# Edge scores: the one-hot matrix is compared on VectorE, transposed on TensorE and copied by ScalarE, in place of a comparison against a broadcast row of indices

**Trace summary.** The page is one execution under the profiler, slowest core; times in us unless marked ns, Lnnn a source line. Parts: engine busy times, 40 slices in busy tenths (PEclk is TensorE's granted clock), DMA queues, the critical chain, the costliest instruction groups (busy, mean ns, idle before and its releaser), DMA issues. The chain is left out here.

```text
span 4365.8 us, 65842 instructions
## 1 busy us (share of the span) xinstructions
PE 3193.2 (73%) x12792; PEld 2363.1 (54%) x12793; DVE 2177.5 (50%) x3911; ACT 1156.2 (26%) x2798; POOL 957.4 (22%) x1148
## 2 busy tenths in 40 slices
PE   4655555636667644999997989899968876655979
PEld 3532333324445333577775777777756645644568
DVE  6354555566663385111114555555558848953222
ACT  1000000006663411233332000000039824443312
POOL 1255555521110000000001444444420000000013
PEclk9755555559999775899998999999989998877989
DMA  1688888845550000000002555555530000003234
GB/s 59 203 253 255 254 260 259 269 147 159 160 159 29 17 0 16 7 7 14 7 7 91 163 160 163 163 163 166 166 100 0 0 17 0 0 0 127 96 105 142
DMA packets 249607, 476.76 MB, mean 109 GB/s; under 512 B 33482, under 2 KB 139794, under 8 KB 248138
## 3 DMA queue, kind: packets, MB, share of 16 engines
q1 hardware_dynamic: 158602, 257.21, 19.2%
q0 software_dynamic: 60416, 190.96, 14.2%
q10 hardware_dynamic: 30528, 27.80, 2.5%
HBM read 387.57 MB, written 89.26 MB: 109 GB/s over the span
## 5 line engine op out<-in xcount | busy, mean ns | idle before, releaser
L463 PE MATMUL bank<-scores_k,scores_hotT 128*128 x848 | 413.1, 639 | 356.0 <-issue 199.9
L1362 POOL DMA_INDIRECT conv_h<-table_h,conv_ix x424 | 409.6, 966 | 1108.1 <-ACT conv_ix L1353 1001.4
L1413 PE MATMUL bank<-conv_w,conv_eT 128*128 128x256 f32 x2532 | 584.1, 381 | 0.0
L463 PEld LDWEIGHTS bank<-scores_k,scores_hotT 128*128 128x128 f32 x848 | 238.1, 310 | 530.7 <-issue 495.3
L1413 PEld LDWEIGHTS bank<-conv_w,conv_eT 128*128 128x128 f32 x2532 | 483.8, 191 | 66.7
L448 POOL DMA_INDIRECT scores_qv<-table_qv,scores_ix x424 | 403.2, 951 | 504.4 <-issue 289.7
L824 PE MATMUL bank<-attend_pv,attend_hot 128*128 128x260 f32 x848 | 237.6, 404 | 118.9 <-POOL attend_pv L767 79.1
L1312 DVE SCALAR_TENSOR_TENSOR x<-bank,soft_w,x 128x256 f32 x200 | 96.8, 484 | 442.7 <-PE bank L1246 442.7
L1420 PE MATMUL bank<-conv_msg,conv_hot 128*128 128x256 f32 x848 | 229.3, 393 | 85.1 <-DVE conv_msg L1387 85.1
L1274 ACT ACTIVATE soft_h<-bank,soft_bi,soft_sc 128x320 f32<-128x320 f32 x320 | 197.7, 618 | 339.3 <-PE bank L1239 339.3
L1353 ACT ACTIVATE conv_ix<-src 128x2 int32 x212 | 43.2, 204 | 829.9 <-DVE conv_msg L1387 634.4
(11 more groups left out here) (416 smaller groups left out, 5333.2 us busy)
## 6 DMA issues: line engine op xcount, KB each, us to landing
conv_eT<-in_edges SPq DMA_DIRECT2D x212, 384.0 KB
edge_v<-scores_qv SPq DMA_DIRECT2D x212, 256.0 KB
attend_v<-edge_v SPq DMA_DIRECT2D x212, 256.0 KB, 2.7
scores_to<-in_dst_line ACTq DMA_DIRECT2D x212, 128.0 KB
hidden_rows<-rows SPq DMA_DIRECT2D x25, 512.0 KB, 4.1
top_wd<-in_top_wd SPq DMA_DIRECT2D x8, 1024.0 KB, 12.1
scores_qv<-table_qv,scores_ix POOLq DMA_INDIRECT x424
conv_h<-table_h,conv_ix POOLq DMA_INDIRECT x424
```

The source lines that it names most:

```text
L463: mm = nc.tensor.matmul(banks[u][:, g * F:(g + 1) * F], hotT[:, u, g * P:(g + 1) * P], k[:, bass.ds(t, 1), :].rearrange("p t f -> p (t f)" ...
L1362: nc.gpsimd.indirect_dma_start(out=h[:, u, g, :], out_offset=None, in_=m.d_h, in_offset=bass.IndirectOffsetOnAxis(ap=ix[:, u * G + g:u * G ...
L1413: mm = nc.tensor.matmul(banks[u][:, g * F:(g + 1) * F], eT[:, u, g, c], w[:, c], start=c == 0, stop=c == EC - 1)
```

**Old kernel.**

- median of 3 runs: 4365.43 us (4362.69 to 4369.79)
- the profiled execution: its own time, its span: 4367.52 us, 4365.8 us
- mean granted TensorE clock: 0.845
- busy: TensorE, its weight loads, VectorE, ScalarE, GpSimd: 73%, 54%, 50%, 26%, 22%

**Computes.**

```python
q = (feat @ Wq.T + bq).reshape(n, H, D)
k = (feat @ Wk.T + bk).reshape(n, H, D)
...
e = jnp.einsum('ehd,ehd->eh', q[src], k[dst]) * scale
```

**Change tried.** VectorE compares the node numbers (along the row) with the destination index of each partition's edge, so that edges lie on the partitions (`hot`); this is done three steps ahead of the product. TensorE transposes the two 128x128 blocks into one of four PSUM banks that the stage did not use before, two steps ahead of the multiplication in its program, and ScalarE copies the result to `hotT`. The broadcast load goes away. ScalarE makes the index of step s+3 after the copy of step s.

```diff
--- before.py
+++ after.py
@@ -397,14 +397,13 @@
         k = st.sb("k", [P, NT, F])
         ix = st.sb("ix", [P, UN * G], I32)
         qv = st.sb("qv", [P, UN, G, 2 * F])
-        to = st.sb("to", [P, UN, G * P], I32)
+        hot = st.sb("hot", [P, UN, G, P])
         hotT = st.sb("hotT", [P, UN, G * P])
         qk = st.sb("qk", [P, 2, G * F])
         dot = st.sb("dot", [P, 2, G, HEADS])
-        freed, reduced, index, hots, k_made, scored = (
-            st.sem(x) for x in ("freed", "reduced", "index", "hots", "k_made", "scored"))
+        freed, reduced, index, hots, turned, copied, k_made, scored = (
+            st.sem(x) for x in ("freed", "reduced", "index", "hots", "turned", "copied", "k_made", "scored"))
         k_loaded, gathers, seen = st.sem("k_loaded"), st.sem("gathers"), st.sem("seen")
-        arrived = [st.sem(f"arrived{u}") for u in range(UN)]
         stored = [st.sem(f"stored{u}") for u in range(UN)]
         gathered = [st.gather_sem(f"gathered{g}") for g in range(UN * G)]
         with nc.Block() as block:
@@ -428,14 +427,31 @@
             @block.scalar
             def _(act):
                 act.sem_inc(freed, UN)
-                with act.Fori(0, rounds_of(act, m)) as r:
+
+                def index_of(r, u):
+                    t, i = step_at(act, m, r * UN + u)
+                    act.wait_ge(freed, r * UN + (u + 1))
+                    nc.scalar.activation(ix[:, u * G:(u + 1) * G], m.src[:, bass.ds(i, G)], ACT.Copy).then_inc(index, 1)
+
+                def copy(r, u):
+                    act.wait_ge(turned, r * UN + (u + 1 + UN))
+                    act.wait_ge(k_made, r * UN + (u + 1))
+                    nc.scalar.activation(hotT[:, u], banks[UN + u][:, 0:G * P], ACT.Copy).then_inc(copied, 1)
+                last = last_round(act, m)
+                for u in range(3):
+                    t, i = step_at(act, m, u)
+                    nc.scalar.activation(ix[:, u * G:(u + 1) * G], m.src[:, bass.ds(i, G)], ACT.Copy).then_inc(index, 1)
+                with act.Fori(0, last) as r:
                     for u in range(UN):
-                        s = act.snap(r * UN + u)
-                        t, i = step_at(act, m, s)
-                        act.wait_ge(hots, s + 1)
-                        act.dma_start(to[:, u], a["dst_line"][0:1, bass.ds(i * P, G * P)].to_broadcast([P, G * P])).then_inc(arrived[u], 16)
-                        act.wait_ge(freed, s + 1)
-                        nc.scalar.activation(ix[:, u * G:(u + 1) * G], m.src[:, bass.ds(i, G)], ACT.Copy).then_inc(index, 1)
+                        copy(r, u)
+                        if u + 3 < UN:
+                            index_of(r, u + 3)
+                        else:
+                            index_of(r + 1, u + 3 - UN)
+                for u in range(UN):
+                    copy(last, u)
+                    if u + 3 < UN:
+                        index_of(last, u + 3)
 
             @block.gpsimd
             def _(pool):
@@ -453,30 +469,57 @@
             @block.tensor
             def _(pe):
                 pe.wait_ge(k_loaded, 16)
-                with pe.Fori(0, rounds_of(pe, m)) as r:
+
+                def turn(r, u):
+                    pe.wait_ge(hots, r * UN + (u + 1))
+                    pe.wait_ge(copied, r * UN + (u + 1))
+                    for g in range(G):
+                        tr = nc.tensor.transpose(banks[UN + u][:, g * P:(g + 1) * P], hot[:, u, g], m.ident[:])
+                    tr.then_inc(turned, 1)
+
+                def spread(r, u):
+                    t, i = step_at(pe, m, r * UN + u)
+                    pe.wait_ge(copied, r * UN + (u + 1 + UN))
+                    pe.wait_ge(freed, r * UN + (u + 1))
+                    for g in range(G):
+                        mm = nc.tensor.matmul(banks[u][:, g * F:(g + 1) * F], hotT[:, u, g * P:(g + 1) * P],
+                                              k[:, bass.ds(t, 1), :].rearrange("p t f -> p (t f)"), start=True, stop=True)
+                    mm.then_inc(k_made, 1)
+                last = last_round(pe, m)
+                for u in range(2):
+                    pe.wait_ge(hots, u + 1)
+                    for g in range(G):
+                        tr = nc.tensor.transpose(banks[UN + u][:, g * P:(g + 1) * P], hot[:, u, g], m.ident[:])
+                    tr.then_inc(turned, 1)
+                with pe.Fori(0, last) as r:
                     for u in range(UN):
-                        s = pe.snap(r * UN + u)
-                        t, i = step_at(pe, m, s)
-                        pe.wait_ge(hots, s + (1 + UN))
-                        pe.wait_ge(freed, s + 1)
-                        for g in range(G):
-                            mm = nc.tensor.matmul(banks[u][:, g * F:(g + 1) * F], hotT[:, u, g * P:(g + 1) * P],
-                                                  k[:, bass.ds(t, 1), :].rearrange("p t f -> p (t f)"), start=True, stop=True)
-                        mm.then_inc(k_made, 1)
+                        if u + 2 < UN:
+                            turn(r, u + 2)
+                        else:
+                            turn(r + 1, u + 2 - UN)
+                        spread(r, u)
+                for u in range(UN):
+                    if u + 2 < UN:
+                        turn(last, u + 2)
+                    spread(last, u)
 
             @block.vector
             def _(dve):
-                dve.sem_inc(hots, UN)
+                dve.sem_inc(turned, UN)
+                dve.sem_inc(copied, UN)
                 dve.sem_inc(k_made, UN)
                 dve.sem_inc(reduced, 2)
                 dve.sem_inc(scored, 1)
                 nc.vector.memset(m.scores[:], 0.0).then_inc(scored, 1)
 
+                def same(u, t, i):
+                    nc.vector.tensor_tensor(hot[:, u], m.node_no[:, bass.ds(t * P, P)].unsqueeze(1).to_broadcast([P, G, P]),
+                                            m.dst[:, bass.ds(i, G)].unsqueeze(2).to_broadcast([P, G, P]), ALU.is_equal).then_inc(hots, 1)
+
                 def one_hot(r, u):
                     t, i = step_at(dve, m, r * UN + u)
-                    dve.wait_ge(arrived[u], r * 16 + 16)
-                    dve.wait_ge(k_made, r * UN + (u + 1))
-                    nc.vector.tensor_scalar(hotT[:, u], to[:, u], m.node[:, bass.ds(t, 1)], None, ALU.is_equal).then_inc(hots, 1)
+                    dve.wait_ge(turned, r * UN + (u + 1))
+                    same(u, t, i)
 
                 def score(r, u, more):
                     for g in range(u * G, (u + 1) * G):
@@ -485,10 +528,10 @@
                     dve.wait_ge(reduced, r * UN + (u + 1))
                     nc.vector.tensor_tensor(qk[:, u % 2].rearrange("p (g f) -> p g f", g=G), qv[:, u, :, 0:F],
                                             banks[u][:, 0:G * F].rearrange("p (g f) -> p g f", g=G), ALU.mult).then_inc(freed, 1)
-                    if u + 2 < UN:
-                        one_hot(r, u + 2)
+                    if u + 3 < UN:
+                        one_hot(r, u + 3)
                     elif more:
-                        one_hot(r + 1, u + 2 - UN)
+                        one_hot(r + 1, u + 3 - UN)
                     dve.wait_ge(freed, r * UN + (u + 1 + UN))
                     dve.wait_ge(scored, r * UN + (u + 1))
                     nc.vector.tensor_reduce(dot[:, u % 2], qk[:, u % 2].rearrange("p (g h d) -> p g h d", g=G, h=HEADS),
@@ -499,10 +542,9 @@
                     at = m.scores[:, :, bass.ds(i, G)]
                     nc.vector.tensor_tensor(at, at, dot[:, u % 2].rearrange("p g h -> p h g"), ALU.add).then_inc(scored, 1)
                 last = last_round(dve, m)
-                for u in range(2):
+                for u in range(3):
                     t, i = step_at(dve, m, u)
-                    dve.wait_ge(arrived[u], 16)
-                    nc.vector.tensor_scalar(hotT[:, u], to[:, u], m.node[:, bass.ds(t, 1)], None, ALU.is_equal).then_inc(hots, 1)
+                    same(u, t, i)
                 with dve.Fori(0, last) as r:
                     for u in range(UN):
                         score(r, u, True)
@@ -2275,7 +2317,6 @@
     a["after_scan"] = np.concatenate([dst[1:], end]).reshape(-1, ROW_TILES * P)
     e = np.concatenate([f["edge_attr_384"], np.zeros((EP - E, ED), np.float32)])
     a["edges"] = e.reshape(ET, P, EC, P).transpose(3, 0, 2, 1)
-    a["dst_line"] = dst[None]
     for n in "qkv":
         a[f"gnn_w{n}"], a[f"gnn_b{n}"] = _kxn(f[f"L0_gnn_W{n}"].T), _row(f[f"L0_gnn_b{n}"])
     a["gnn_wskip"], a["gnn_bskip"] = _kxn(f["L0_gnn_Wskip"].T), _row(f["L0_gnn_bskip"])
```

**After the run.** Run time went up by 4.4%.

The changed kernel takes 4555.37 us (median of 8 runs, 4552.46 to 4557.02) against 4363.31 us for the kernel before: a ratio of 1.0442, 95% interval 1.043 to 1.0453. It is slower by 192 us.

The account below looks back on a forecast made before the run. A serial chain of 4.55 us a step at TensorE's low clock was taken to bound the score stage: 212 x (4.55 - 3.53) is +216 us, 4582 us, less a little for higher-clock stretches, 4560 us; range 4400 to 4640 us.

Parts of the forecast that it names:

- The chain: Score stage: product, comparison, two transposes, multiplication and their waits become serial in each step, 4.55 us against 3.53 before.
- the hand-over from comparison to transposes: Score stage, between VectorE's comparison and TensorE's transposes: a wait put at 0.26 us a step.
- the two transposes: Score stage, TensorE: estimated at 0.9 us for both in a step at the low clock.
- the gap between product and comparison: Score stage, VectorE: idle time put at 0.1 us a step.
- the hand-over to the product: Score stage, from TensorE's multiplication to VectorE's product: a wait put at 0.1 us a step.
- The clock: Score stage, TensorE: low clock for most of the stage, about 65% busy with a pause of 1.6 us each step.
- its two cases, low and full clock: Score stage: low clock gives 4.55 us a step, 4582 us; full clock 3.1 to 3.2 us, near 4285 us.
- The way to the other side: Score stage: steady rhythm earns the full clock, step 3.1 to 3.2 us, kernel near 4285 us; faster by over 0.2%: 0.20.
- What the change removes: Score stage: the broadcast transfer, one of three kinds a step, and the comparison's wait for it; no size in the sum.
- the stalls: Score stage before the change: pauses between bursts of steps, for the gathers and the broadcast rows of indices; no size given.
- The sum: Score stage: 212 x (4.55 - 3.53) is +216 us, 4582 us; stretches at the higher clock take a little off.

**Why the prediction was right.**

The main cause of the 4.4% is a serial chain from one step's product to the next one's, closed by TensorE's program order and by how far ahead the comparison runs, at TensorE's low clock. Each step now takes 4.41 us in place of 3.53. Putting the multiplication of a step ahead of the later step's transposes, with all the work kept, brought the kernel from 4.4% to 0.55% above the kernel before; letting the comparison run one step further ahead, with TensorE's order kept, brought it to 0.54%. The clock alone does not do that: at 0.98 to 1.00 of the clock, with the changed kernel's orders kept, it stayed 1.5% above. The forecast of 4560 us had this mechanism; that it came within 5 us of the measured 4555.37 is luck, for terms that were too large and too small cancel.

- **The chain.** The prediction read from the diff that the transposes of step s+2 stand ahead of the multiplication of step s and need the comparison made after the product of step s-1, and summed the links to 4.55 us. The trace shows these links in this order, 4.41 us a step on the mean. Two terms were too large: the hand-over from comparison to transposes measured 0.05 us and not 0.26, the two transposes 0.69 and not 0.9. One was too small: the gap between product and comparison is 0.31 us on the mean (65.2 us over 212) and not 0.1; no row gave 0.1, and the comparison's row in the kernel before had 0.39 us of idle time ahead of it. The gap between transposes and multiplication, 0.10 us on the mean, had no term, and the hand-over to the product, put at 0.1, was 0.03 in the turn shown. The errors partly cancel.
- **The clock.** Foretold was that TensorE would stay at its low clock, 65% busy with a pause of 1.6 us in each step. It was granted 0.50 throughout (1.2 of its 2.4 GHz), 62% busy, and a pause in the trace is 1.60 us. The clock was worth less than the prediction hung on it: its two cases, low and full clock, lie 297 us apart (4582 and 4285), 6.8% of the kernel's time. With useless multiplications in the pause the clock went to 1.00, and the kernel came from 4.4% to 1.5% above the kernel before, 2.9 points.
- **The way to the other side.** The prediction held that at the full clock the step would be 3.1 to 3.2 us and the kernel faster than before. With the filled pause the step was 3.6 us on the mean, and the kernel so filled was still slower than the kernel before. That step of the prediction was mis-sized: transposes and multiplication came down as foretold (to 0.44 and 1.12 us), but TensorE stood idle 0.63 us a step ahead of the multiplication, where the low clock had 0.10. Whether the filling itself makes that idle time is open.
- **What the change removes.** The prediction gave the broadcast load no price in its sum, and that holds: the kernel before without these loads in the loop took 1.0025 times as long, although they had 14.7% of the DMA engines' time. So nothing was there to set against the chain. What the prediction said of the stalls, that they are for the gathers and for the broadcast rows, does not hold for the rows: VectorE's idle time ahead of the comparison was 136.2 us with the loads and 122.0 without them, and without them a third of the steps still lasted 5.35 us on the mean, the others 2.42.
- **The sum.** 212 steps by 0.88 us are 187 us, and 192 were measured; 195 were forecast, 216 for the chain with some taken off for stretches at the full clock. There were none to speak of (0.50 in every stretch from 250 to 1100 us), but the chain was shorter by about as much.

What holds the step at about 3.5 us where there is no chain, in the kernel before and with the chain broken, is in good part found in VectorE's own instruction stream. Between a quarter and about a third of the steps hold register, branch or semaphore instructions that take some 0.7 us each in place of 0.05, and last 5.0 to 5.7 us; the other steps last 2.4 to 2.7. Leaving the loads out, or a clock of 0.84 to 0.92 with the multiplication in front and the filling behind it, did not change that: the mean step stayed at 3.5 us. In the changed kernel and in the one with the filled pause the register instructions of this kind take at most 0.075 us. Open stays why these instructions are slow there, and where the last 0.5% comes from in the two kernels whose chain was broken.

**What to carry to other kernels.**

When a stage is put into an in-order engine's program ahead of an older step's work, follow what it waits for back to the product of which step: a look-ahead of two on one engine and of three on another leaves a lead of one step where the later stage stands in front, and the step becomes the sum of the links. One more step of lead, or the older work in front, took the loss from 4.4% to 0.5% here. A transfer that is seen busy, here with a seventh of the DMA engines' time, is worth removing only where a step ends on it: measure the old kernel without it first. And a mean step can hide two kinds of step: look at the single ones before the mean is put down to a resource.

**What the runs showed of the hardware that was not expected.**

More work on TensorE made a kernel faster: two unread multiplications in each step, about 1.03 us of busy time, raised the granted clock from 0.50 to 1.00 and cut the step from 4.41 to about 3.6 us, 2.9 points of the ratio. The pauses ahead of the transposes were mostly 1.4 to 1.8 us at 0.50 and 0.5 to 0.7 us with the filling in. The Trainium skill, "TensorE: Matmul & The Clock Gate", section "What's actually happening", says that the throttled clock is the default and that activity releases it; these two kernels agree, 0.50 without the filling and 1.00 with it.

VectorE's register instructions, 0.05 us each as a rule, took some 0.7 us each in about a third of the steps of the kernel before, one behind the other while VectorE stood idle. This came in every kernel without the chain and in neither of the two with it, and no run here shows the cause.
